# Column-split weight loads and finer waits around the attention output projection

**Profiler page.** One profiled execution on the slowest core, in us unless ns is written; L12 is line 12 of the kernel. 1 busy time (PEld: TensorE's weight loads), 2 busy tenths in 40 slices (PEclk: granted clock), 3 DMA queues, 4 the chain that ended last, 5 costly groups with the idle time before them and its releaser, 6 DMA issues.

```text
span 2452.1 us, 35761 instructions; the slowest of 8 cores (2431.3 to 2452.1 us)
## 1 busy us (share of the span) xinstructions
PE 1968.2 (80%) x13216; PEld 1311.2 (53%) x13216; DVE 517.5 (21%) x840; ACT 557.3 (23%) x1121; POOL 257.8 (11%) x441
## 2 busy tenths in 40 slices
PE   0597799899999999999999999992576777766654
PEld 0243344578877778777788777781343334332221
DVE  0010011010011110111100111101513333433555
ACT  0211122222222222222222222220243333332000
POOL 0000000000000000000000000000132323233442
PEclk9998899999999999999999999995655555565787
DMA  9634412300001000010000100006286878787997
GB/s 139 93 45 74 79 44 54 67 27 10 18 27 40 27 14 23 18 40 27 23 13 19 39 27 27 2 18 135 65 169 173 166 181 160 190 156 190 304 309 255
DMA packets 225669, 213.82 MB, mean 87 GB/s; under 512 B 147104, under 2 KB 171680, under 8 KB 225184
## 3 DMA queue, kind: packets, MB, share of 16 engines
q0 software_dynamic: 98384, 109.21, 23.2%
q10 hardware_dynamic: 36864, 67.13, 7.6%
q1 hardware_dynamic: 90256, 35.20, 6.7%
HBM read 161.28 MB, written 75.50 MB: 97 GB/s over the span
## 4 chain that ended last, share of the span: by engine, by line
PE 62%; DMA 21%; DVE 7%; SPq 4%; issue 3%; ACT 1%; POOL 1%; DVEq 1%; ACTq 0%; POOLq 0%
PE pb L125 54%; DMA intersp<-arenaB 8%; DMA arenaC<-hsp 8%; PE pb L122 8%; SPq L111 4%; DVE arenaA L132 2%; DMA qsp<-qstage 2%; DVE arenaB L132 2%; DVE arenaF L134 1%; DMA xbf<-x 1%; POOL arenaB L111 1%; DVEq L134 1%; DVE bnbuf L134 1%; DMA arenaB<-f 1%; DVE arenaA L134 0%
## 5 line engine op out<-in xcount | busy, mean ns | idle before, releaser
L125 PE MATMUL pb<-arenaA,arenaB 128*128 128x256 bf16 (+1 forms) x4032 | 582.1, 289 | 35.1 <-ACT arenaA L132 21.9
L125 PE MATMUL pb<-arenaA 128*128 128x512 bf16 x1856 | 468.0, 395 | 159.0 <-DMA arenaA<-xbf 90.8
L125 PE MATMUL pb<-arenaA,arenaC 128*128 128x256 bf16 x4120 | 538.7, 275 | 12.6 <-DVE arenaA L132 7.4
L125 PEld LDWEIGHTS pb<-arenaA,arenaB 128*128 128x128 bf16 (+1 forms) x4032 | 413.5, 105 | 147.0 <-issue 93.6
L125 PEld LDWEIGHTS pb<-arenaA,arenaC 128*128 128x128 bf16 x4120 | 403.6, 98 | 67.4 <-issue 19.1
L132 ACT ACTIVATE arenaA<-pb,smalls 128x256 bf16<-128x256 f32 x512 | 242.3, 473 | 762.2 <-PE pb L122 728.6
L125 PEld LDWEIGHTS pb<-arenaA 128*128 128x128 bf16 x1856 | 182.4, 101 | 392.3 <-issue 200.5
L125 PE MATMUL pb<-arenaB 128*128 128x512 bf16 (+1 forms) x384 | 164.7, 520 | 152.0 <-DVE arenaB L132 66.4
L134 DVE RECIPROCAL arenaF<-pb 128x256 f32<-128x256 f32 x16 | 28.1, 1758 | 892.3 <-PE pb L122 892.3
L125 PEld LDWEIGHTS pb<-arenaB 128*128 128x128 bf16 (+1 forms) x384 | 40.8, 112 | 269.1 <-issue 257.0
L122 PE MATMUL pb<-arenaA,arenaB 128*128 128x256 bf16 (+1 forms) x576 | 166.2, 289 | 0.0
(11 more groups left out here) (53 smaller groups left out, 1093.4 us busy)
## 6 DMA issues: line engine op xcount, KB each, us to landing
arenaC<-hsp POOLq DMA_DIRECT2D x160, 256.0 KB, 3.8
intersp<-arenaB ACTq DMA_DIRECT2D x128, 256.0 KB, 3.4
arenaB<-intersp POOLq DMA_DIRECT2D x128, 256.0 KB, 8.4
arenaB<-f POOLq DMA_DIRECT2D x128, 128.0 KB, 5.2
y<-arenaF ACTq DMA_DIRECT2D x32, 512.0 KB, 8.4
xbf<-x POOLq DMA_DIRECT2D x4, 2048.0 KB, 23.1
qsp<-qstage ACTq DMA_DIRECT2D x64, 128.0 KB, 2.2
arenaA<-qsp SPq DMA_DIRECT2D x16, 512.0 KB, 3.9
```

The lines of the kernel that those rows point to most:

```text
L125: e.matmul(o, l, r, start=st, stop=sp))
```

**Old kernel.**

| What | Value |
|---|---|
| Three timed runs | 2446.41, 2701.07 and 2706.21 us (median 2701.07) |
| The profiled execution: its own time | 2453.68 us |
| The profiled execution: its span (slowest core) | 2452.1 us |
| Spans of the 8 cores | 2431.3 to 2452.1 us |
| TensorE matmuls busy | 1968.2 us, 80% |
| ScalarE, VectorE, GpSimd busy | 557.3, 517.5, 257.8 us |
| First matmul starts at | 90.81 us |
| TensorE waiting for VectorE's arenaA writes, 500 to 1565 us | 39.3 us in 27 waits |
| TensorE waiting for ScalarE's arenaA writes, 500 to 1565 us | 19.0 us in 14 waits |

**Task.**

```python
def _L0_attn_ref(x, W_qkv, b_qkv, W_out, b_out):
    qkv = x @ W_qkv + b_qkv                       # x is 8 x 4096 x 1024, W_qkv is 1024 x 3072
    q, k, v = jnp.split(qkv, 3, axis=-1)
    scores = jnp.einsum('bqd,bkd->bqk', q, k) * inv_sqrt_d
    attn = jax.nn.softmax(scores, axis=-1)
    ctx = jnp.einsum('bqk,bkd->bqd', attn, v)
    return ctx @ W_out + b_out

def _L0_ffn_ref(x, controller, f1, f2, bias):
    ...  # in groups of 16 tokens, each of 64 experts takes the token with the highest logit
    inner = jax.nn.relu(jnp.einsum('...besd,desf->...besf', sel, f1) + bias)
    inter = jnp.einsum('...besf,esfd->...besd', inner, f2)
    out = jnp.einsum('...besd,...btes->...btd', inter, perm)
    return out.reshape(x.shape)

x = _layernorm(x + _L0_attn_ref(x, ...), axis=-1)
x = _layernorm(x + _L0_ffn_ref(x, ...), axis=-1)
```

**Change tried.** Three things are changed. The QKV weight load is cut into 24 transfers of 1024 columns in place of 8 of 3072, all the Q columns first, then K, then V, each with its own semaphore that the first block's Q, K and V matmuls wait for. The output projection waits for each scaled context chunk by itself in place of the last of them. And the fourth hoisted exponential is put before the second half of the output projection, while the context sums of a tile's first key tile wait for banks 4 and 5 only when they come to them.

```diff
-    for k in range(NCH):
-        dma("gpsimd", "wc%d" % k, A[:, k * 3072:(k + 1) * 3072],
-            wqkv_d[k * 128:(k + 1) * 128, :])
+    for koff, pref in ((0, "wc"), (1024, "wck"), (2048, "wcv")):
+        for k in range(NCH):
+            dma("gpsimd", "%s%d" % (pref, k),
+                A[:, k * 3072 + koff: k * 3072 + koff + 1024],
+                wqkv_d[k * 128:(k + 1) * 128, koff:koff + 1024])
...
-                    if b == 0 and kind == "Q" and m == 0:
-                        wait("tensor", "wc%d" % k, 16)
+                    if b == 0 and m == 0:
+                        wait("tensor",
+                             ("wc%d" if kind == "Q" else "wck%d") % k, 16)
...
+                    if b == 0 and sub == 0 and half == 0:
+                        wait("tensor", "wcv%d" % k, 16)
...
-                for pbi in (2, 3, 4, 5, 6):
+                for pbi in (2, 3, 6):
                     semx, valx = bank_free[pbi]
                     wait("tensor", semx, valx)
...
+                if kt == 0 and half == 0 and pbi in (4, 5):
+                    semx, valx = bank_free[pbi]
+                    wait("tensor", semx, valx)
...
-        relv = 0
+        relvs = []
...
-            relv = v_op("tensor_tensor", A[:, CX + c * 256: CX + (c + 1) * 256],
-                        pb[pbi][:, half * 256:(half + 1) * 256], FP[:, 0:256],
-                        ALU.mult, inc=True)
+            relvs.append(
+                v_op("tensor_tensor", A[:, CX + c * 256: CX + (c + 1) * 256],
+                     pb[pbi][:, half * 256:(half + 1) * 256], FP[:, 0:256],
+                     ALU.mult, inc=True))
+        relv = relvs[-1]
...
-                wait("tensor", "sV", relv)
...
+                    if sub == 0 and half == 0:
+                        wait("tensor", "sV", relvs[c])
...
+            if NHE > 3:
+                ce[3] = mk_ce(3)
         hv1, tt1, slot1 = do_outproj(1, 4, 5, defer_spill=True)
         if do_hoist:
             if NHS > 4:
                 wait("tensor", "sC", ce[2])
                 cs[4] = scores_mms(4, nqcols)
-            if NHE > 3:
-                ce[3] = mk_ce(3)
```

**Predicted.** Between two query tiles TensorE was taken to be bound by VectorE. The terms of 46, 7 and 8 us sum to 61 us off 2453.68 us, giving 2393 us, in a range from 2362 to 2424 us.

**Effect.** Change in run time: -2.3%.

The changed kernel is faster: its median is 2394.03 us against 2448.95 us before, and the ratio of the two is 0.9774 with a 95% interval of 0.9751 to 0.9797.

The account below looks back on a forecast made before the run.

Parts of the forecast that it names:

- The wait and the clock behind it: Ahead of the output projection: per-chunk waits remove about 2.2 us of wait plus slow matmuls, 2.9 us 16 times, 46 us.
- the clock's part: In the projection after the wait: if the clock stays up, another 0.5 to 1 us of slow matmuls goes.
- The end of the passage: Wait for the fourth exponential goes; four context matmuls, 0.44 us, move ahead of the wait for banks 4 and 5: 7 us.
- The start of the kernel: Before the first matmul: smaller weight transfers may let the x transposes through earlier, 8 us, between 0 and 30.
- The way to miss 2%: Clock drops between query tiles all the same and transposes still end with the weight loads: 42 us gained, or 2411 us.

Follow-up runs that it names:

- tail changes alone: Kernel before with only the fourth exponential moved ahead of the second projection half and the waits for banks 4 and 5 moved to their context sums: 2426.94 us, ratio 0.9908.

**Why the prediction was right, and where a term was off.**

The prediction gave 2393 us, in a range from 2362 to 2424 us, with a chance of 0.6 for more than 2% faster. Measured were 2394.03 us and a ratio of 0.9774. The total is right, and the main mechanism is right: TensorE waited for scaled chunks that it did not need yet, and a low clock followed the wait. Two of the three terms were sized too low and one too high, and these errors cancelled: forecast were 46, 7 and 8 us, the traces show about 50, 11 and nothing. That the forecast time is within 1 us of the measured one is luck on top: it was counted from 2453.68 us, 5 us above the median of the kernel before, and the medians lie 55 us apart and not 61.

**The main cause.** Between two query tiles TensorE waited 2.31 us for the last of eight context chunks that VectorE scales, though its first projection matmul needs only the first chunk. With a wait for each chunk, and nothing else changed, the kernel took 2399.7 us against 2450.86 us, a ratio of 0.979, where the full change has 0.9774. In the attention stage, which is the sum of the 16 query tiles, it took away 44.2 of the 61.1 us.

**The wait and the clock behind it, forecast at 2.9 us a passage and 46 us in all.** The two traces of core 2 show 3.2 us in most passages (from 9.65 to 6.44 us between the start of the third hoisted scores group and the end of the first projection half, the 20 matmuls of the first 128 queries) and 3.5 us in the last tile, about 50 us in all. Of the 3.2 us, 2.4 us are the gap ahead of the projection and 0.8 us the faster first half. The forecast made the clock's part conditional and put it at 0.5 to 1 us. The part is real: when the idle time was filled with ten useless matmuls, the granted clock stayed at 1.00, the first half took 4.72 us instead of 6.31 us, and the kernel became faster (ratio 0.9944) while doing more. So the low clock cost 1.59 us where it fell, which was in 107 of 120 passages. The changed kernel collects only half of it, since its first eight matmuls now follow VectorE, which scales a chunk every 0.34 us: they take 2.69 us instead of 1.89 us at full clock, and the half takes 5.52 us. The Trainium skill, page "TensorE: Matmul & The Clock Gate", section "Part 1: The HAM clock gate", states that the array runs at either 2.4 or 1.2 GHz and that the place where it switches varies from run to run. This case agrees: the windows of the runs show 0.50 and 1.00, that is 1.2 and 2.4 GHz, where one level filled them and values between where it switched inside. And the same wait of 2.31 us was followed by a first half of 4.71 us in some passages and of about 6.3 us in most, even within one run.

**The end of the passage, forecast at 0.44 us a passage and 7 us in all.** This term was too low. The stretch from the projection's last matmul to the fifth context matmul fell from about 4.4 to 3.6 us, 0.76 us a passage, 11 us over 15. The forecast counted only the four context matmuls (0.44 us) that now run ahead of the wait for banks 4 and 5. The traces have 0.32 us more: TensorE used to resume 0.46 us after VectorE's last layer norm instruction ended (1072.42 to 1072.88 us) and now resumes after 0.15 us (1049.19 to 1049.34 us). The trace's records of wait instructions show why. Before, three more of them (for banks 5 and 6 and for the exponential) stood between the one that ended last and the matmul, and they passed one after the other, 0.106 us apart; now none does. The three are there in 117 of 120 passages on the 8 cores before (95 of them resumed after 0.46 us, the others after up to 0.64 us), and TensorE resumed after 0.15 us in all 120 passages of the changed kernel and of the run with the tail changes alone. So 0.44 and 0.32 us make up the 0.76 us.

The tail changes alone measured a ratio of 0.9908 and 17.8 us in the attention stage. Together with the 44.2 us of the chunk waits alone that is 62.0 us, and the full change has 61.1 us. That the sum fits so well is partly chance: with the tail changes alone the clock held behind the 2.31 us wait about four passages a core more often than before, worth 6 us that the full change gets from the chunk waits anyway, and with the chunk waits alone it fell behind the tail's waits in about two passages a core, a loss of 4 us that the full change does not have. Moving the exponential and moving the bank waits were not measured apart.

**The start of the kernel, forecast at 8 us between 0 and 30.** This is the step that failed, though inside its own bounds. The argument was that the weight loads fill the DMA engines and hold the x transposes, and that smaller weight transfers let these through sooner. Their issues did begin sooner (the last at 61.20 instead of 87.69 us), but the last transpose still landed at 92 us, and the first matmul started at 92.29 us against 90.81 us. Without the weight split the changed kernel measured 0.9757 against 0.9774 with it, so the split adds nothing. The reading behind the argument was wrong in part: the issue that was held for 30.18 us, from 51.14 to 81.32 us, was held on beyond 67.4 us, when the last weights had landed. What was still in flight was the second part of the x cast, which landed at 84.7 us (90.9 us in the changed kernel), and the last transposes landed right behind it on every core. With the K and V weights and this part of the cast issued only after the transposes had landed, the first matmul started at 46.10 us and the kernel took 2371.37 us, a ratio of 0.9687. The two were not held back apart, so that the cast is the one that mattered is read from the landing times and not tested.

**The way to miss 2%.** The forecast said that the clock might drop in the passage all the same. In the changed kernel the clock stayed up in the first projection half of all 120 passages on the 8 cores, so it did not. Only in the last tile, where no hoisted scores run and a wait of 2.56 us is left ahead of the projection, did it fall, on cores 4 and 5 (a granted 0.77 and 0.75 over the half).

What stays open besides: the weight split alone measured 0.997 (0.9954 to 0.9986), which no stage of its trace accounts for, and which did not show when the split was taken out of the full change.

**What to carry to other kernels.**

When an engine produces operands in pieces and TensorE consumes them in the same order, wait for each piece where it is used; a single wait for the last piece costs the whole production time less whatever runs beside it, and here the slow clock behind the idle time cost two thirds as much again (1.59 us on 2.31 us). Put each wait directly ahead of the instruction that needs it: three waits with nothing left to wait for cost 0.32 us a passage here, because they stood behind the one that ended last. Cutting the weight load into smaller pieces and issuing them as early as before changed how long the issues of the transposes were held, and not when the last of them landed. To get one operand in early, read from the landing times which transfer it really lands behind, hold that one back, and then look for the next small transfer (here the Q spills) that meets it.

**What the runs showed of the hardware.**

- Work without use can pay: 160 extra matmuls of 512 columns in idle time made the kernel 0.6% faster, because the granted clock stayed at 1.00 behind them, in all 120 passages.
- A wait of 2.31 us was followed by a low granted clock in 107 of 120 passages of one run (13 of 15 on cores 1 and 2 each), in 110 of 120 with the weight split alone and in 76 of 120 with the tail changes alone. The projection's first half was 6.20 to 6.31 us or 4.71 us on core 2, with nothing between.
- A wait of 1.32 us and one of 0.51 us close behind it can be followed by the low clock too (0.50 at 840 us with the idle time filled): in 32 of 120 passages there and in 18 of 120 with the chunk waits alone. In the changed kernel the one wait left, 1.24 us, was followed by no slow tile in 120 passages.
- Wait instructions of TensorE with nothing left to wait for still took 0.106 us each where three stood in a row behind the one that ended last: it resumed 0.46 us after VectorE with the three and 0.15 us without.
- A small transfer can be as slow as a large one in flight. In the kernel before, on core 2, ScalarE waited for a spill of 128 KB, whose median landing time over the kernel is 2.2 us, for 21.33 us. It landed at 201.45 us, 0.6 us behind the third part of the x cast (2048 KB, issued at 178.0 us, landed at 200.9 us). This is the chain of waits there:

```profile
179.36 0.70 ACT qstage L132
...
180.12 21.33 DMA qsp<-qstage
...
201.53 0.70 ACT qstage L132
```

TensorE waited behind such a spill twice in the QKV stage of each core, until about 200 and 300 us and for 11 to 16 us each time, and no part of the change touched it.
